# Output projection of the second token tile in two column pieces, 384 and 128

## What was changed

The output is handled in three pieces instead of two tiles: tile 0 whole, columns 0 to 383 of tile 1, and columns 384 to 511 of tile 1. Each has its own PSUM bank, projection, addition, mix, second addition and store. The projection of the last piece goes over the same 32 heads again; after its first 8 heads the mix of the piece before is issued on TensorE.

```diff
--- before.py
+++ after.py
@@ -63,6 +63,8 @@
 KEYS = NPP * PSIZE
 KC = KEYS // P
 STEPS = B * HK
+PIECES = (0, 0, L), (1, 0, L - P), (1, L - P, L)
+MIX_AT = 8
 EPS = 1e-6
 SCALE = float(D) ** -0.5
 NEG = -1e30
@@ -700,7 +702,7 @@
     pX = [bank[i] for i in (5, 7)]
     p_rows = [bank[i] for i in (0, 1)]
     table = [nc.gpsimd.alloc_register(f"page{i}") for i in range(NPP)]
-    pW, pM = [bank[i] for i in (6, 0)], [bank[i] for i in (3, 2)]
+    pW, pM = [bank[i] for i in (6, 0, 1)], [bank[i] for i in (3, 2, 4)]
 
     x2v_ready, proj_done, rotated, summed, squared, rstd_step, rstd_ready = (sem(n) for n in (
         "x2v_ready", "proj_done", "rotated", "summed", "squared", "rstd_step", "rstd_ready"))
@@ -753,10 +755,10 @@
             if g == WO_EARLY:
                 sp.wait_ge(v_in[(B - 1) % 2], 16 * KC * (B // 2))
             sp.dma_start(wo[:, REP * g:REP * (g + 1)], io["wo"][:, REP * g:REP * (g + 1)]).then_inc(wo_in[g], 16)
-        for t in range(NT):
-            sp.wait_ge(out_ready, t + 1)
-            sp.dma_start(io["out"][t], m.x2[:, t]).then_inc(stored, 16)
-        sp.wait_ge(stored, 16 * NT)
+        for n, (t, lo, hi) in enumerate(PIECES):
+            sp.wait_ge(out_ready, n + 1)
+            sp.dma_start(io["out"][t][:, lo:hi], m.x2[:, t, lo:hi]).then_inc(stored, 16)
+        sp.wait_ge(stored, 16 * len(PIECES))
 
     def gpsimd(pool):
         def gather(out, name, idx, done):
@@ -920,24 +922,29 @@
             pe.matmul(out, vn[:, b // TB, D * g:D * (g + 1)], ptn[:, j, b % TB], start=False,
                       stop=True).then_inc(pv_done, 1)
 
-        def project_out(t):
+        def project_out(n, meanwhile=None):
+            t, lo, hi = PIECES[n]
             pe.wait_ge(ot_ready, STEPS // GH // NT * (t + 1))
             if t == 0:
                 pe.wait_ge(new_out, B)
             else:
                 pe.wait_ge(maxed, STEPS)
             for h in range(HQ):
+                if h == MIX_AT and meanwhile:
+                    meanwhile()
                 if t == 0 and h % REP == 0:
                     pe.wait_ge(wo_in[h // REP], 16)
-                last = pe.matmul(pW[t][:], q[:, h // REP, TB * t:TB * (t + 1), :, h % REP].rearrange("p b s -> p (b s)"), wo[:, h],
-                                 start=(h == 0), stop=(h == HQ - 1))
+                last = pe.matmul(pW[n][:, 0:hi - lo],
+                                 q[:, h // REP, TB * t:TB * (t + 1), :, h % REP].rearrange("p b s -> p (b s)"),
+                                 wo[:, h, lo:hi], start=(h == 0), stop=(h == HQ - 1))
             last.then_inc(wo_done, 1)
 
-        def mix(t):
+        def mix(n):
+            t, lo, hi = PIECES[n]
             pe.wait_ge(diag_ready, t + 1)
-            pe.wait_ge(added, t + 1)
+            pe.wait_ge(added, n + 1)
             pe.wait_ge(pt_ready, STEPS)
-            pe.matmul(pM[t][:], diag[:, t].rearrange("p b s -> p (b s)"), m.x2[:, t],
+            pe.matmul(pM[n][:, 0:hi - lo], diag[:, t].rearrange("p b s -> p (b s)"), m.x2[:, t, lo:hi],
                       start=True, stop=True).then_inc(mixed, 1)
 
         for u in range(NU):
@@ -972,7 +979,8 @@
         weigh(STEPS - 1)
         mix(0)
         project_out(1)
-        mix(1)
+        project_out(2, lambda: mix(1))
+        mix(2)
 
     def scalar(act):
         def squares(r):
@@ -1110,13 +1118,17 @@
             dve.tensor_copy(q[:, g:g + GH, b].rearrange("p g s h -> p g (s h)"),
                             pO[half % 2][:].rearrange("p (g n) -> p g n", g=GH)).then_inc(ot_ready, 1)
 
-        def add_out(t):
-            dve.wait_ge(wo_done, t + 1)
-            dve.tensor_tensor(m.x2[:, t], pW[t][:], m.x2[:, t], ALU.add).then_inc(added, 1)
-
-        def add_mix(t):
-            dve.wait_ge(mixed, t + 1)
-            dve.tensor_tensor(m.x2[:, t], pM[t][:], m.x2[:, t], ALU.add).then_inc(out_ready, 1)
+        def add_out(n):
+            t, lo, hi = PIECES[n]
+            dve.wait_ge(wo_done, n + 1)
+            x = m.x2[:, t, lo:hi]
+            dve.tensor_tensor(x, pW[n][:, 0:hi - lo], x, ALU.add).then_inc(added, 1)
+
+        def add_mix(n):
+            t, lo, hi = PIECES[n]
+            dve.wait_ge(mixed, n + 1)
+            x = m.x2[:, t, lo:hi]
+            dve.tensor_tensor(x, pM[n][:, 0:hi - lo], x, ALU.add).then_inc(out_ready, 1)
 
         for r in range(NR):
             rotate(r)
@@ -1141,8 +1153,9 @@
         add_out(0)
         leave_out(STEPS // GH - 1)
         add_mix(0)
-        add_out(1)
-        add_mix(1)
+        for n in (1, 2):
+            add_out(n)
+            add_mix(n)
 
     return Programs(sync, gpsimd, tensor, scalar, vector)
 
```

## What the kernel has to compute

```python
o = jnp.einsum('bhqk,bkhd->bqhd', probs, v_all).reshape(bsz, seqlen, HQ * D)   # 32 heads of 128
x = x + jnp.einsum('bse,de->bsd', o, Wo)                                       # Wo: 512 x 4096
...
W = weights[condition]                                                         # 32 x 32 for each batch
x = x + jnp.einsum('bct,bcd->bdt', x, W)
```

## The kernel as it stood

| | before |
|---|---|
| time, median of 3 runs | 384.82 us |
| profiled execution | 385.9 us |
| its span, slowest core (7) | 383.8 us |
| spans of the 8 cores | 376.4 to 383.8 us |
| PE busy | 367.9 us (96%) |
| PEld (weight loads) busy | 247.4 us (64%) |
| DVE busy | 202.0 us (53%) |
| granted TensorE clock of the cores | 0.989 to 1.000 |
| store of one tile, 256 KB, issue to landing | 2.0 us |
| clock in the second projection, 350.9 to 378.6 us | 1.00 |

### Its profile

How to read it: one execution, slowest core, us unless ns; L and a number is a source line. 1 busy time by engine, 2 the same in 40 slices (tenths; PEclk the granted TensorE clock), 3 DMA queues, 4 the chain that set the end, 5 groups by cost and what they waited for, 6 DMA issues and landing times.

```text
span 383.8 us, 6267 instructions; the slowest of 8 cores (376.4 to 383.8 us)
## 1 busy us (share of the span) xinstructions
PE 367.9 (96%) x2112; PEld 247.4 (64%) x2112; DVE 202.0 (53%) x585; ACT 192.5 (50%) x548; POOL 156.5 (41%) x270
## 2 busy tenths in 40 slices
PE   8958699999999999999999999999999999999995
PEld 3435655744454444687777877777777777777773
DVE  5767275354554533777666767676676662002001
ACT  5113175368878872565756666656757662000000
POOL 7786706265755451667072636436170000000000
PEclk9989899999999999999999999999999999999999
DMA  7768963979999215062405060503239790000000
GB/s 143 203 142 177 210 226 85 300 211 290 318 298 387 85 30 192 1 220 66 154 6 216 3 219 2 191 31 129 91 98 358 255 376 13 0 0 29 0 0 27
DMA packets 21785, 55.45 MB, mean 144 GB/s; under 512 B 3225, under 2 KB 12250, under 8 KB 19194
## 3 DMA queue, kind: packets, MB, share of 16 engines
q1 hardware_dynamic: 15690, 35.57, 31.2%
q0 software_dynamic: 5600, 19.43, 14.8%
q10 hardware_dynamic: 464, 0.06, 0.1%
HBM read 54.45 MB, written 0.61 MB: 143 GB/s over the span
## 4 chain that ended last, share of the span: by engine, by line
PE 58%; DVE 1%; issue 0%; ACT 0%
PE bank L918 15%; PE bank L932 14%; PE bank L894 14%; PE bank L903 7%; PE bank L920 4%; PE bank L904 2%; PE bank L874 1%; PE bank L940 1%; PE bank L882 0%; ACT sm_t L1015 0%; DVE sm_t L1092 0%; DVE x L1119 0%; DVE new_v L1072 0%; DVE sm_t L1104 0%; DVE rden_t L1102 0%
## 5 line engine op out<-in xcount | busy, mean ns | idle before, releaser
L848 PE MATMUL bank<-wqkv,keys 128*128 128x512 f32 x160 | 72.2, 594 | 0.0
L1015 ACT ACTIVATE sm_t<-sm_t,nm_t 128x544 f32<-128x544 f32 x64 | 47.9, 748 | 48.0 <-DVE nm_t L1097 46.2
L918 PE MATMUL bank<-pt_t,wqkv 128*128 128x128 f32 x512 | 67.7, 275 | 0.0
L781 POOL COPY keys<-wqkv 128x256 f32 x112 | 43.1, 434 | 57.7 <-issue 57.7
L894 PE MATMUL bank<-keys,q 128*128 128x512 f32 x128 | 66.2, 600 | 0.0
L918 PEld LDWEIGHTS bank<-pt_t,wqkv 128*128 128x128 f32 x512 | 62.2, 192 | 0.8
L1023 ACT ACTIVATE pt_t<-bank 128x512 f32<-128x512 f32 x64 | 37.7, 589 | 42.7 <-PE bank L904 42.6
L932 PE MATMUL bank<-wqkv,q 128*128 128x512 f32 x128 | 55.6, 595 | 0.0
L903 PEld LDWEIGHTS bank<-ident,sm_t 128*128 128x128 f32 x256 | 31.7, 141 | 34.2 <-issue 24.7
L932 PEld LDWEIGHTS bank<-wqkv,q 128*128 128x128 f32 x128 | 39.3, 308 | 15.7 <-DVE q L1110 0.8
L1092 DVE CUSTOM_DVE_ANT_0 sm_t<-bank,rope,fmax_t 128x512 f32<-128x512 f32 x64 | 47.6, 744 | 0.1
(11 more groups left out here) (161 smaller groups left out, 501.6 us busy)
## 6 DMA issues: line engine op xcount, KB each, us to landing
wqkv<-in_wqkv SPq DMA_DIRECT2D x12, 1024.0 KB, 16.8
wqkv<-in_k_pages SPq DMA_DIRECT2D x8, 1024.0 KB
wqkv<-in_wo SPq DMA_DIRECT2D x8, 1024.0 KB, 11.2
q<-kpad SPq DMA_DIRECT2D x4, 304.0 KB, 5.9
wqkv<-kpad SPq DMA_DIRECT2D x4, 304.0 KB, 10.7
wqkv<-in_wb_t SPq DMA_DIRECT2D x1, 1024.0 KB, 8.2
keys<-in_xr SPq DMA_DIRECT2D x1, 512.0 KB, 5.3
new_k<-in_x SPq DMA_DIRECT2D x1, 512.0 KB, 12.5
```

Of the source, the lines that this page charges most:

```text
L781: last = pool.tensor_copy(stage[:, b % K_RING, i:i + 1], cache[:, bass.ds(page, 1)])
L848: last = pe.matmul(pJ[u % len(pJ)].rearrange("p g d -> p (g d)"), x[:, c], weights[:, n % W_RING, c], start=(c == 0), stop=(c == LC - 1))
L918: pe.matmul(out, vg[:, b % 2, c, D * g:D * (g + 1)], pt[:, j, P * c:P * (c + 1)], start=(c == 0), stop=False)
L1015: act.activation(sm[:, i % 3], sm[:, i % 3], ACT.Exp, bias=nm[:, i % 3:i % 3 + 1], scale=SCALE, accum_out=den[:, i % 4:i % 4 + 1]).then_in ...
```

## Timing with the edit

The kernel now needs 1.5% more time.

The kernel with the change takes 391.51 us against 385.77 us before (medians of 5 runs each; the 384.82 us above is the median of the first 3 of before). The ratio is 1.0152, with a 95% interval of 1.0102 to 1.0201, so about 5.9 us of 385 slower (3.9 to 7.7). Executions in which one die ran at a visibly lower clock are left out of this and all later ratios but not out of the medians, so a ratio isn't exactly that of two medians.

What follows compares the result with a forecast made beforehand. TensorE was taken to bound the kernel's end: 20.8 + 14.7 + 0.4 = 35.9 us instead of 27.8, so +8.1, less 1.7 of tail, is +6.4 on 384.8, giving 391.2, stated as 391.0 us; range 387.5 to 393.0.

Steps and rivals of the forecast that it cites:

- The wide piece: Last projection, 384-column pass: time scales with its columns, 384/512 of 27.78 us, so 20.8 us.
- The pace of the narrow piece: Last projection, 128-column pass: bound by strided weight loads at 0.23 us each, 64 x 0.23 = 14.7 us.
- The counter-case: 128-column pass: 0.23 us gap is a start-up effect, matmuls run at their columns, 7.0 us; time 383.8 us.
- the case for 387: 128-column pass: weight loads and short matmuls hide part of each other, giving a time of 387 us.
- The mix inside the narrow piece: Mix of the 384-column piece, inside the 128-column pass: 0.65 us, some over a load, so 0.4 us added.
- The tail after the projection: Add with hand-overs, mix, add and store after the last projection: from 5.1 to about 3.4 us, saving 1.7.

## Review

### Why the prediction was right

It forecast 391.0 us, 6.4 us more than before; measured were 391.51 us, a ratio of 1.0152 (1.0102 to 1.0201), and in the trace 6.6 us more from the start of the last projection to the end of the span.

The main cause of the slowdown is that the 128-column pass over the 32 heads is bound by its weight loads. Each load takes every fourth fp32 element of `q` and needs 0.231 us (48 records in 11.07 us), while 128 columns need 0.108 us, so the pass takes about 14.8 us instead of the 7 that its columns are worth. With the same weights copied to adjacent elements on ScalarE, and nothing else changed in that pass, 48 records took 5.36 us and the ratio to the kernel before went from 1.0152 to 1.000 (0.9963 to 1.0037; 383.83 us against 384.12 in the same series).

Point by point:

- The wide piece was taken as 384/512 of 27.78 us, 20.8. It took 20.8 at full clock: with 0.325 us for a matmul record the load still hides.
- The pace of the narrow piece was read ahead of the run from one pair of loads at the start of the old projection, where no long matmul stood between them: merged 0.54 us, less one load of 0.31, is 0.23 us. Measured 0.231 on average, 0.233 from start to start. The mechanism was right, but the number owes something to luck. The first of the two loads starts at 350.82 us and the second at 351.04, so they stand 0.21 to 0.22 us apart; the load to take off was the second one, with 0.33 us (lines below). By 0.21 the pass would have been put at 13.4 us and the time at 389.9, still inside the range. The counter-case, that this gap was a start-up effect and the pass would run at its columns, fell: with 0.233 us over the whole pass a load in a long row comes even a little later than in that first pair. Nor did loads and short matmuls hide part of each other, which was the case for 387.
- The mix inside the narrow piece was taken as 0.4 us of its 0.65, the rest hidden over a load. It stands in the chain with its whole 0.65, and the 0.12 that it hid shows behind it, where two records start 0.11 us apart (371.44 and 371.55) instead of 0.23. So it cost 0.52 on balance, and the term was about 0.1 us too small.
- The tail after the projection was taken to shrink by 1.7 us, from 5.1 to 3.4. It shrank by 1.9, to 3.2, which makes up for half of the 0.4 us by which the cost was forecast too small (8.1 against 8.5): the hand-over with its add from 0.83 to 0.43, the mix from 1.11 to 0.47, the last add from 0.69 to 0.29, and from the last add's end to the span's end from 2.5 to 2.0. The idea of the change works in the trace, but is worth less than a quarter of the 8.5 us that it costs (36.3 - 27.8).
- The clock plays no part: 1.00 granted in the last projection before and after.
- A fixed cost for each added instruction pair is ruled out in two ways. In one run the loads of the narrow piece differed only in the distance between elements, and one followed the other after 0.11 to 0.12 us (adjacent and every second) and after 0.23 to 0.24 (every fourth and every eighth). And with the cut at column 256, where as many instructions are added but a record needs 0.217 us by its columns and so covers most of a load, the projection with its mix took 30.6 us instead of 36.3 and the ratio fell to 1.0072 (1.0025 to 1.012).

The second load of that first pair before, and the durations of the loads there (start us, us; then duration ns min/median/max, first and last start us):

```profile
351.04 0.76 PEld L932 LDWEIGHTS bank<-wqkv,q 128*128 128x128 f32 x2
...
L932 PEld LDWEIGHTS bank<-wqkv,q x66: 307/308/330, 345.7 to 377.7; 128*128 128x128 f32 x66
```

The Trainium skill, page "TensorE: Matmul & The Clock Gate", section "LDWEIGHTS (loading the stationary operand)", puts a load at its columns over 1.2, in ns; for 128 columns that gives an estimate of 107 ns. The traces agree for adjacent elements (0.11 us) and not for every fourth (0.231 us): that rule has no term for the distance between the elements. The page "Advanced Engine Details and Errata", section "Memory Cachelines", says that SBUF, the on-chip memory that holds `q`, is read in 16-byte lines and that at least two accesses must fall on a line to hide its latency. With fp32 that would mean free at every second element and dear from every fourth on, which is what was measured; the runs show the paces, not the mechanism.

### What to carry to other kernels

Before an accumulation is cut into narrower column pieces, compare the pace of its weight loads, not their busy time, with the duration of the narrowest matmul: every piece repeats all the loads, and they are free only while they hide. The pace can be read from a stretch where two loads follow each other directly (the merged time less the second load), better over a row of them: the first pair here stood 0.21 us apart, the row 0.233. If the weights are strided, repack them on an idle engine first; then the cut costs nothing here, though the gain of about 1 us that the trace shows is within the noise of a 384 us kernel.

### What the runs showed of the hardware

- A 128 x 128 fp32 weight load has a record of 192 ns and a pace of 0.11 us with adjacent elements, 196 ns and 0.12 us at every second, 308 to 330 ns and 0.233 us at every fourth, 335 ns and 0.238 us at every eighth. At the first two, 128 columns need 0.108 us themselves, so the load alone may be quicker there. I had not expected every second one to be free, nor the step from 4 to 8 to be almost free.
- With every fourth element a record of 128 columns and one of 256 both came every 0.233 us, though their columns are worth 0.108 and 0.217; one of 384 came every 0.325. The longer of load and columns set the pace, and nothing was added for the shorter.
- A last store of 64 KB in 512-byte rows landed in 1.5 us, one of 256 KB in 2.0: a quarter of the bytes saves 0.5 us.
- A VectorE add from PSUM took 692 ns for 512 columns, 558 for 384, 425 for 256 and 292 for 128.
